# A two-layer graph network on one core: second layer, carry product after the next tile's first maxima, edges turned first, four slots masked ahead of the exponentials

## The edit

VectorE's `carry_on` moves from ahead of `products(now, 0)` to behind the next tile's `first_maxima`; it now waits for ScalarE's copy of the second bank (`b_copied_out`) in place of the totals' end (`b_summed`), and that copy waits for `b_summed` alone. TensorE turns the edges at the head of its body and multiplies the negated new maxima into `gap` after totals 4 and 5. ScalarE copies the turned edges and masks slots 0 and 1 ahead of the fill, and masks slots 2 and 3 ahead of the exponentials (before: behind them).

```diff
 # ScalarE
+                    if at := tile(t, q, 2):
+                        n, b, r = at
+                        act.wait_ge(turned, n + 1)
+
+                        wait(act, w_made, J * (n - 1))
+                        act.copy(et[:, b % 2, :, :], pt[0:KS, :, :]).then_inc(et_copied, 1)
+                    if ahead:
+                        mask_slots(ahead, 0, 2)
                     if last:
                         n, b, r = last
                         act.wait_ge(a_summed, n + 1)
                         wait(act, b_copied_out, n)
                         act.activation(ps[:, 1, :], ps[:, 0, :], ACT.Identity, scale=word(b, KEEP)).then_inc(b_filled, 1)
                         act.copy(state[:, b % 4, 2 * C:4 * C], ps[:, 0, :]).then_inc(a_copied, 1)
-                    if at := tile(t, q, 2):
-                        n, b, r = at
-                        act.wait_ge(turned, n + 1)
-
-                        wait(act, w_made, J * (n - 1))
-                        act.copy(et[:, b % 2, :, :], pt[0:KS, :, :]).then_inc(et_copied, 1)
                     if ahead:
-                        mask_slots(ahead, 0, 2)
+                        mask_slots(ahead, 2, H)
                     if now:
                         n, b, r = now
                         for half in (1, 0):
...
                     if ahead:
-                        mask_slots(ahead, 2, J)
+                        mask_slots(ahead, H, J)
                     if last:
                         n, b, r = last
-                        if isinstance(n, int) and n == NT - 1:
-                            act.wait_ge(b_summed, n + 1)
-                        else:
-                            act.wait_ge(carried, n + 2)
+                        act.wait_ge(b_summed, n + 1)
                         act.copy(state[:, b % 4, 4 * C:6 * C], ps[:, 1, :]).then_inc(b_copied_out, 1)
 # TensorE
+                    if next_but_one:
+                        n, b, r = next_but_one
+                        pe.wait_ge(tile_in[b], 32 * (r + 1))
+                        wait(pe, et_copied, n)
+                        for i in range(J):
+                            ins = pe.transpose(pt[0:KS, i, :], edge[:, b, i, 0:EW - 1].bitcast(BF16)[:, 0:KS], identb[:, :])
+                        ins.then_inc(turned, 1)
                     if now:
                         n, b, r = now
-                        wait(pe, carried, n)
                         wait(pe, corr_done, n)
                         wait(pe, chain, MS * (n - 1) + 4)
                         pe.matmul(gap[:, :], ident[:, :], state[:, (b - 1) % 4, C:2 * C], start=True, stop=False)
...
-                    if next_but_one:
-                        n, b, r = next_but_one
-                        pe.wait_ge(tile_in[b], 32 * (r + 1))
-                        wait(pe, et_copied, n)
-                        for i in range(J):
-                            ins = pe.transpose(pt[0:KS, i, :], edge[:, b, i, 0:EW - 1].bitcast(BF16)[:, 0:KS], identb[:, :])
-                        ins.then_inc(turned, 1)
                     if ahead:
                         weigh(ahead, 4)
                         weigh(ahead, 5)
-                    if now:
-                        n, b, r = now
-                        pe.wait_ge(chain, MS * n + 5)
-                        pe.matmul(gap[:, :], nident[:, :], state[:, b % 4, 0:C], start=False, stop=True).then_inc(gap_done, 1)
                     if done:
                         n, b, r = done
                         pe.wait_ge(p_done, H * (n + 1))
                         pe.wait_ge(b_filled, n + 1)
                         total(done, 4)
                         total(done, 5)
+                    if now:
+                        n, b, r = now
+                        pe.wait_ge(chain, MS * n + 5)
+                        pe.matmul(gap[:, :], nident[:, :], state[:, b % 4, 0:C], start=False, stop=True).then_inc(gap_done, 1)
                     if ahead:
                         weigh(ahead, 6)
                         weigh(ahead, 7)
 # VectorE
                     v.wait_ge(corr_done, n + 1)
-                    wait(v, b_summed, n)
+                    wait(v, b_copied_out, n)
                     wait(v, a_copied, n)
...
                     if now:
-                        carry_on(now)
                         products(now, 0)
                     if ahead:
                         first_maxima(ahead)
+                    if now:
+                        carry_on(now)
```

More of the change, by code:

```diff
@@ L1130, in body @@
                         ins.then_inc(fourth_used, 1)
[L1131 to L1136, removed]
                     if at := tile(t, q, 2):
@@ L1144, in body @@
                         mask_slots(ahead, 0, 2)
+                    if last:
+                        n, b, r = last
+                        act.wait_ge(a_summed, n + 1)
+                        wait(act, b_copied_out, n)
+                        act.activation(ps[:, 1, :], ps[:, 0, :], ACT.Identity, scale=word(b, KEEP)).then_inc(b_filled, 1)
+                        act.copy(state[:, b % 4, 2 * C:4 * C], ps[:, 0, :]).then_inc(a_copied, 1)
+                    if ahead:
+                        mask_slots(ahead, 2, H)
                     if now:
```

## The program it belongs to

```python
def _L1_gnn_ref(feat, efeat, W_msg, b_msg, W_attn, b_attn, src, dst):
    w_m = (efeat @ W_msg + b_msg).reshape(E, in_f, -1)
    w_a = (efeat @ W_attn + b_attn).reshape(E, in_f, -1)
    h_src = feat[src][:, :, None]
    e1 = w_m * h_src
    e2 = w_a * h_src
    seg_max = jax.ops.segment_max(e2, dst, num_segments=N)
    ex = jnp.exp(e2 - seg_max[dst])
    denom = jax.ops.segment_sum(ex, dst, num_segments=N)
    attn = ex / denom[dst]
    ft = jax.ops.segment_sum(e1 * attn, dst, num_segments=N)
    return ft.sum(axis=1)
edge_index = jnp.stack([src, dst])
x = _layernorm(x + _L0_gnn_ref(x, edge_attr_8, node_vec1, ..., edge_index), axis=-1)
x = _layernorm(x + _L1_gnn_ref(x, edge_attr_16, L1_gnn_W_msg, ..., src, dst), axis=-1)
```

## Where the time went without the edit

| what | before |
|---|---|
| time, median of 3 runs | 4884.76 us (4883.4 to 4885.23) |
| time of the profiled execution, its span | 4884.95 us, 4883.2 us |
| VectorE (DVE) busy, share of the span | 4599.3 us, 94% |
| TensorE (PE) busy | 4144.5 us, 85% |
| GpSimd (POOL) busy | 3565.3 us, 73% |
| ScalarE (ACT) busy | 3097.8 us, 63% |
| 3500 to 3600 us (second layer): DVE, ACT, PE, POOL busy | 98.28, 89.07, 85.39, 80.50 us |

### Profiler output for the unedited kernel

How to read it: one execution, slowest core, us unless ns; L and a number is a source line. 1 busy time by engine, 2 the same in 40 slices (tenths; PEclk the granted TensorE clock), 3 DMA queues, 4 the chain that set the end, 5 groups by cost and what they waited for, 6 DMA issues and landing times. The chain is left out here.

```text
span 4883.2 us, 72871 instructions
## 1 busy us (share of the span) xinstructions
PE 4144.5 (85%) x18349; PEld 2089.2 (43%) x18349; DVE 4599.3 (94%) x8106; ACT 3097.8 (63%) x8097; POOL 3565.3 (73%) x2969
## 2 busy tenths in 40 slices
PE   2299999999999999788888888888888888888870
PEld 2155555555555555433333333333333333333330
DVE  3499999999999999699999999999999999999987
ACT  1133333333333333188888888888888888888864
POOL 6577777777777765288888888888888888888855
PEclk6599999999999999699999999999999999999995
DMA  6322222222222221022222222222222222222224
GB/s 220 91 57 56 56 56 56 56 56 56 55 55 56 56 56 53 22 82 88 86 82 87 88 86 83 87 88 86 83 86 88 86 84 86 88 86 84 85 82 118
DMA packets 291418, 380.08 MB, mean 78 GB/s; under 512 B 127096, under 2 KB 216257, under 8 KB 290624
## 3 DMA queue, kind: packets, MB, share of 16 engines
q1 hardware_dynamic: 193117, 273.24, 16.5%
q0 software_dynamic: 97728, 86.25, 8.8%
q10 hardware_dynamic: 416, 19.20, 1.2%
HBM read 155.72 MB, written 241.80 MB: 81 GB/s over the span
## 5 line engine op out<-in xcount | busy, mean ns | idle before, releaser
L1100 POOL DMA_INDIRECT xg<-x1tab,edge x1712 | 2150.3, 1256 | 523.2 <-issue 515.6
L845 PE MATMUL pagg<-ohh,stt 128*128 128x512 bf16 x5136 | 1726.5, 379 | 33.6 <-DVE ohh L757 29.1
L1185 PE MATMUL ps<-work,ident 128*128 128x512 f32 x3424 | 1594.9, 598 | 90.7 <-DVE work L1300 89.8
L846 PE MATMUL pagg<-ohh,stt 128*128 128x270 bf16 x5136 | 1431.2, 279 | 0.0
L1185 PEld LDWEIGHTS ps<-work,ident 128*128 128x128 f32 x3424 | 632.4, 190 | 731.5 <-issue 632.9
L1248 DVE TENSOR_TENSOR work<-pw,xg 128x1024 f32<-128x1024 f32 x856 | 907.6, 1080 | 16.5 <-DMA xg<-x1tab,edge 14.7
L634 POOL DMA_INDIRECT bg<-btab,mt x428 | 563.3, 1316 | 334.6 <-DMA mt<-meta 265.1
L845 PEld LDWEIGHTS pagg<-ohh,stt 128*128 128x128 bf16 x5136 | 502.8, 98 | 704.8 <-DVE ohh L757 83.1
L801 ACT CAST joined<-rest 128x256 bf16<-128x256 f32 x214 | 87.0, 407 | 1115.8 <-DVE rest L723 1115.8
L1118 ACT ACTIVATE work<-work,mt 128x256 f32<-128x256 f32 x1712 | 735.5, 512 | 0.6 <-DVE work L1248 0.6
L757 DVE TENSOR_SCALAR ohh<-iota_hi,hi 128x782 bf16<-128x782 f16 x1712 | 715.7, 438 | 0.0
(11 more groups left out here) (282 smaller groups left out, 4472.5 us busy)
## 6 DMA issues: line engine op xcount, KB each, us to landing
ssum<-state SPq DMA_DIRECT2D x214, 512.0 KB
smax<-state SPq DMA_DIRECT2D x214, 256.0 KB
etab<-joined SPq DMA_DIRECT2D x214, 204.0 KB, 1.9
edge<-etab SPq DMA_DIRECT2D x214, 204.0 KB, 2.3
xg<-x1tab,edge POOLq DMA_INDIRECT x1712
tab<-in_edge_attr_dram ACTq DMA_DIRECT2D x1, 12500.0 KB, 62.7
mt<-meta SPq DMA_DIRECT2D x428, 7.5 KB, 2.1
bg<-btab,mt POOLq DMA_INDIRECT x428
```

Source lines behind the costliest of these rows:

```text
L845: pe.matmul(pagg[:, 0, :], w, ohh[:, h, i, 0:CUT], start=False, stop=False, skip_group_check=True)
L846: ins = pe.matmul(pagg[:, 1, 0:HI - CUT], w, ohh[:, h, i, CUT:HI], start=False, stop=False, skip_group_check=True)
L1100: g.indirect_dma_start(xg[:, b % 4, i, :], None, x1tab, bass.IndirectOffsetOnAxis(ap=edge[:, b, i, EW - 1:EW], axis=0)).then_inc(x_in[b % ...
L1185: return pe.matmul(ps[:, i // G4, :], ident[:, :], work[:, b % 4, i, :, :, :].rearrange("p i a o -> p (i a o)"), start=False, stop=i % G4 ...
```

## On the chip

Change in run time: +5.5%.

The changed kernel takes 5153.05 us, median of 8 runs (5144.04 to 5164.43), against 4885.26 us before (8 runs, 4883.4 to 4886.19): ratio 1.0549, 95% interval 1.0537 to 1.0561, 268 us more. Over 214 tiles that is 1.25 us per tile. The profiled executions have spans of 5147.2 and 4883.2 us, 264.0 us apart.

The account below looks back on a forecast made before the run. VectorE was taken to bound the second layer's 214 tiles. At most 0.3 us per tile, 60 us, was cut to 0.1 us, 21 us: 4884.8 less 21 is about 4864 us, range 4820 to 4908.

Parts of the forecast that it names:

- VectorE bounds, and its idle ahead of the carry product goes: Second layer, carry product: 0.18 us idle and some 0.1 us lost overlap go, at most 0.3 us per tile.
- GpSimd as hidden second limit: Second layer: gathers run without a break; one meeting the SBUF-to-SBUF subtraction takes 2.37 us, mean 1.26 us.
- seven gathers in place of eight: Rival, second layer: GpSimd fits seven into VectorE's period; each tile grows 0.15 us, 4917 us; chance of slower 0.28.
- a gather that used to slip through: After the last edge product: the long SBUF-to-SBUF product meets it; one reason for keeping only 0.1 us per tile.
- The late fill: ScalarE's second-bank fill, behind edge copy and two masks, delays slots 6 and 7 weights; 0.15 us per tile, chance 0.28.

## Afterwards

### Why the prediction was wrong

**Main cause.** The forecast was 4864 us, 21 us less than before; the kernel took 5153.05 us, 268 us more. Each tile needs eight indirect gathers from GpSimd. A gather takes 0.94 us alone. One that begins in a VectorE instruction with both sources in SBUF (products, subtraction, maxima) is, with few exceptions, held until 0.82 us after it, or after a row of such instructions. The change made VectorE's tile shorter, 12.12 us instead of 12.51, and with it moved the moments at which the gathers meet this work: in 73 of 132 tiles counted the gather that meets the first products (`products(now, 0)`) began some 0.18 us into them and was held through them and both maxima, 3.05 us, where it was 1.45 us. The mean gather went from 1.260 to 1.417 us, GpSimd had no time left, and 8 x (1.417 + 0.30) = 13.8 us became the time of a tile. Over 1712 gathers this is 263.6 us, of 264.0 us between the profiled spans. With two gathers per tile left out and the rest of the change kept, the kernel took 4803.96 us; that takes away the whole loss and shows the gain that lay under it. Its gathers were held even longer, 1.592 us on average, so a hold costs time only where GpSimd has none to spare.

**VectorE bounds, and its idle ahead of the carry product goes.** This step was right for VectorE, and the gain larger than forecast: the estimate was at most 0.3 us per tile, of which the prediction kept 0.1 us. VectorE's own tile fell by 0.39 us, and with six gathers the kernel gained 81.8 us over before (0.39 x 214 is 83).

**GpSimd as hidden second limit.** This was named, with the right sign, and then priced wrong; it is the step that failed. The prediction took 0.15 us per tile as the price of seven gathers in place of eight and gave it the smaller chance. It is 1.25 us net per tile: a tile short by one or two gathers is quick, and every third or so pays with 16 to 18 us. The trace before had the sign of it: GpSimd's gathers and gaps filled 2000 us (1611.7 busy, 389.7 idle, of which 4.9 us was waiting for a free buffer). The gathers did not set the time of that kernel, as with six of them it took 4905.18 us, but GpSimd had nothing to spare for gathers held longer. Eight of them in 12.51 us, with three held (1.45, 1.53 and 2.37 us), was a rhythm between VectorE and GpSimd that the change broke. With the order of TensorE and ScalarE alone changed, and the carry product where it was, tiles of 12.2 to 12.3 us got seven gathers each, and the kernel took 5015.57 us. Making the tile longer again does not restore it: with a 0.61 us copy out of PSUM added to each of VectorE's tiles the kernel took 5097.01 us, and most tiles of 12.65 us still got seven.

**Where the hold comes from.** The prediction laid the danger on the products now meeting a gather that used to slip through. But a gather met them before as well, at 1.45 us each; what is new is that it is held through the maxima too. Some 1.2 us more in 73 of 132 tiles is about 140 us over 214 tiles, an estimate of this part; the rest lies in the other holds and was not taken apart. With the carry product, a PSUM instruction, put between products and maxima, no gather took more than 1.36 us in the stretch from 2400 to 3000 us, all eight came through in every tile, and the kernel took 4944.44 us, 209 us less than the changed one. That run breaks the row and also shifts the other meetings (the gather at the subtractions took 1.16 us in place of 2.36), so the 209 us is the price of both together. The kernel stays 60 us slower than before.

**The late fill.** The prediction feared that ScalarE's fill of the second bank, now behind edge copy and masks, delays TensorE and the weights of slots 6 and 7. It does, by 3.37 us for the fill and 3.21 us for the weights, but only in tiles whose gathers were late: from 2400 to 4400 us TensorE waited over 2 us for the fill 49 times, and each of these waits ended 5.4 us behind a wait of ScalarE for gathered rows; in the other tiles it waited 1.7 us or less. In the late ones TensorE stands nearly still, its granted clock falls to 0.50 (1.2 GHz), and four totals take 3.75 us instead of 1.88. With six gathers the same order costs VectorE no time: it was busy 199.59 of 200 us. As the main cause it is excluded. With the carry product moved and the orders of TensorE and ScalarE left as before, the kernel was slower still, 5215.15 us, but for another reason: GpSimd waited 199.2 of 2000 us for free buffers, no engine waited for gathered rows, and by the waits ScalarE's fill stood 3.2 us a tile behind totals that begin only after the carry product. So that run does not price a part of the change. Whether the changed kernel would be faster with the fill put back was not tried.

**Who waits for whom.** In these traces gathers wait for VectorE. The other way round little is seen: in the kernel before with six gathers, two VectorE instructions with both sources in SBUF, 0.06 us behind each of which a gather begins that isn't held, took 526 and 519 ns instead of 474 and 475. In the Trainium skill, "SBUF — State Buffer", section "Who interferes with whom", VectorE and GpSimd share a port pair as an exclusive lock, and whoever issues first makes the other wait until it is done. The held gathers agree with it; the two VectorE instructions grow by 0.04 to 0.05 us, which is no wait for a whole gather of 0.94 us, and their gathers are not held although they begin second. The page names a VectorE instruction with two SBUF inputs as contending with a GpSimd instruction that reads SBUF, and reports `tensor_tensor` as not stalling a DMA. Here an fp32 `tensor_tensor` with both inputs in SBUF does hold an indirect gather, 2.37 us for 0.94 us; the measurement decides.

### What to carry to other kernels

Add busy and gap of GpSimd's DMA issues before you call it idle: in the kernel before the page says 73%, while in this stage it waited for 4.9 of 2000 us. Gathers issued by GpSimd were lengthened here by VectorE's SBUF-to-SBUF work, from 0.94 to as much as 3.05 us, so count how many get through in one of VectorE's tiles, and try an instruction that works on PSUM between long ones of the other kind. A faster bounding engine may break such a rhythm: here 82 us of gain, seen with six gathers, came back as 268 us of loss.

### What was not expected of the hardware

- Work added to VectorE made the kernel faster: a 0.61 us copy out of PSUM in every tile, 5097.01 us instead of 5153.05.
- Work taken from GpSimd made the kernel before slower: six gathers instead of eight, 4905.18 us instead of 4885.8 us, with VectorE's short instructions 0.04 to 0.05 us longer.
- A held gather isn't always let in at the end of the instruction in which it began. Begun 0.57 us into the first products it came through behind them (1.45 us, before); begun 0.17 to 0.21 us into them it was held through the two maxima as well (3.05 us); begun 0.83 to 0.91 us into them, in the kernels with only the orders of TensorE and ScalarE changed or with the copy added, it was mostly held through the maxima again (2.3 to 2.4 us). With the subtractions 0.06 us made the difference: begun 0.81 us into them a gather took 2.36 us, begun 0.87 us into them 1.16 us. And 0.2 us into the second products it took 1.82 us. The moment matters, and what lies behind it the runs leave open.
